# LN3's residual as rows on DVE, LN3 and LN4 moments on ACT, one product for the attention's numerator and denominator, and new instruction lists

## The chip, the cores and the metric

The kernel runs on one core of a Trainium2 chip. Its engines work side by side, each through its own list of instructions in order: PE (TensorE, matrix products), DVE (VectorE), ACT (ScalarE), POOL (GpSimd) and SP (SyncE, which here only starts DMAs). They meet only at semaphores. The metric is the device time of one execution in microseconds (us).

## The reference

The input is 8 x 1024 tokens of 128 numbers, in fp32. Every token goes through four blocks, each followed by a layer norm of the block's input plus its output.

```python
x = LN(x + L0_attn(x))   # linear attention, 16 heads of 8, over all tokens of a sequence, and inside it:
                         #   x1 = LN(x + attn(x)) * g1 + beta1           (LN1)
                         #   u  = LN(x1 + relu(x1 W1 + b1) W2 + b2) * g2 + beta2   (LN2), 128 -> 512 -> 128
                         # the outer norm, LN(x + u), is LN3
x = LN(x + tanh(x Wa Wb Wc + bias))          # LN4
x = LN(x + L1_attn(x))   # 16 x 16 softmax over the heads of ONE token, no mixing of tokens   (LN5)
x = LN(x + L1_ffn(x))    # the one of 8 experts with the largest gate, 128 -> 128 -> 128      (LN6/7)
```

In L0_attn, Q and K go through elu + 1, and a sequence's K'V (masked to its heads) and the sums of K are collected over all of its 1024 tokens before any token's result can be formed.

## The kernel before

The 8192 tokens are cut into 16 chunks of 512 (4 tiles of 128). A token-wise pipeline runs 24 steps; in step s each stage works on chunk s minus its lag: LAG_IN 0 (Q, K, V), LAG_MLP 2 (linear attention, LN1, MLP, LN2), LAG_TANH 3 (LN3, tanh, LN4), LAG_HEADS 4 (scores and softmax over heads), LAG_OUT 5 (weighting by the probabilities, LN5), LAG_GATE 6 (gate, choice and rank of the expert), LAG_ROUTE 8 (scatter of the rows to the expert's region). After the steps a table is built and 18 groups of expert tiles run; the change does not touch that part.

The order within a step is written out by hand as one list for each engine (the four functions named body), the same in each step. A wait holds everything behind it on its engine. The names that matter:

- PE: linear_attn forms the denominators (bank 5, 16 columns a tile) and the numerators (bank 0, 128 columns a tile) in two rounds of products with the same stationary operand; n2T_mm transposes LN2's result; s3_mm centres x and LN2's result and adds them in PSUM; o_sums adds up, for one tile, 16 transposes of weighted values that POOL made.
- DVE: heads_qk and heads_scores are two 128x2048 instructions a tile, eight in a step; softmax_top, softmax_sub, softmax_total and softmax_inv serve two tiles at a time; choose and places (every second step) pick the expert and the row; tanh_sum and tanh_moments make LN4's input and moments.
- POOL: weigh makes one tile's 16 weighted copies of V in four 128x512 instructions (16 in a step); probs divides the softmax of two tiles; rsqrt_of and rsqrt turn moments into 1/sqrt; scatter issues four indirect DMAs.
- ACT: all copies out of PSUM, exp, tanh, relu, and for LN1, LN2, LN3 and LN5 the squares with their sums (square) and the normalisation. Only LN4's moments come from DVE.

x is loaded once, transposed by the host, and kept for four chunks; s3_mm is its last reader. DVE's list in the steps reads:

```python
attn_den(st); attn_z(st); attn(st)
heads_qk(st, 0); heads_qk(st, 1); heads_scores(st, 0); heads_scores(st, 1)
heads_qk(st, 2); softmax_top(st, 0); softmax_sub(st, 0); heads_qk(st, 3)
softmax_total(st, 0); softmax_inv(st, 0); tanh_sum(st); tanh_moments(st)
heads_scores(st, 2); heads_scores(st, 3); softmax_top(st, 1); softmax_sub(st, 1)
elu_k(st); choose(st); places(st); kv_blocks(st); elu_q(st)
softmax_total(st, 1); softmax_inv(st, 1)
```

Of the kernel before, what the change touches and what calls it, by code (L numbers as in the profile page):

```python
# [12 lines left out]
P = 128  # L13
# [29 lines left out]
class Step:  # L43
# [39 lines left out]
def build(nc, t, out, routed):  # L83
    x_d = t["L0_attn_x"]
# [5 lines left out]
    with ExitStack() as ctx:  # L90
# [7 lines left out]
        kv_acc, o_acc = bank[6], bank[7]  # L98

# [7 lines left out]
        minus_one = sb("minus_one", [P, TILES])  # L107
# [24 lines left out]
        cols = sb("cols", [P, FF + 5])  # L132
        col_rows = sb("col_rows", [FF + 5, P])
# [15 lines left out]
        xT = [sb(f"xT{i}", [P, CHUNK]) for i in range(4)]  # L149
# [5 lines left out]
        kv = sb("kv", [P, P + HEADS])  # L155
# [8 lines left out]
        n2 = sb("n2", [P, CHUNK])  # L164
        uT = sb("uT", [P, CHUNK])
# [25 lines left out]
        sq_sum = {k: sb(f"sq_sum{k}", [P, TILES]) for k in (1, 2, 3, 5)}  # L191
        squared = {k: sem(f"squared{k}") for k in (1, 2, 3, 5)}
# [5 lines left out]
        stats = {k: sb(f"stats{k}", [P, TILES, 6]) for k in (4, 6, 7)}  # L198
        mean_var = {k: sb(f"mean_var{k}", [P, TILES, 2]) for k in (4, 6, 7)}
        minus_mean = {k: sb(f"minus_mean{k}", [P, TILES]) for k in (4, 6, 7)}  # L200
        var_eps = {k: sb(f"var_eps{k}", [P, TILES]) for k in norms}
        rstd = {k: sb(f"rstd{k}", [P, TILES]) for k in norms}
        shift = {k: sb(f"shift{k}", [P, TILES]) for k in (4, 6, 7)}
        stats_done = {k: sem(f"stats_done{k}") for k in (4, 6, 7)}
        eps_added = {k: sem(f"eps_added{k}") for k in norms}
        moments_ready = {k: sem(f"moments_ready{k}") for k in (4, 6, 7)}
        rstd_ready = {k: sem(f"rstd_ready{k}") for k in norms}
        shift_ready = {k: sem(f"shift_ready{k}") for k in (4, 6, 7)}
        normed = {k: sem(f"normed{k}") for k in range(1, 6)}
# [14 lines left out]
        gate_bank = bank[7][:, 0:TILES * EXPERTS]  # L224
        rank_bank = bank[7][:, 64:64 + (PAIR + 1) * EXPERTS]
# [15 lines left out]
        def slots_by_expert(a):  # L241
# [34 lines left out]
        x_in = [sem(f"x_in{i}") for i in range(4)]  # L276
# [14 lines left out]
        den_psum, den_ready, z_ready = sem("den_psum"), sem("den_ready"), sem("z_ready")  # L291
        num_psum, attn_ready = sem("num_psum"), sem("attn_ready")
        attnT_psum, attnT_ready = sem("attnT_psum"), sem("attnT_ready")
        s_psum = {k: sem(f"s_psum{k}") for k in (1, 2, 3, 5)}
        n1T_psum, x1T_ready = sem("n1T_psum"), sem("x1T_ready")
        h_psum, h_act = sem("h_psum"), sem("h_act")
        n2T_psum, uT_ready = sem("n2T_psum"), sem("uT_ready")
# [43 lines left out]
            for i, name in enumerate(("L0_ffn_bias", "L0_attn_g1", "L0_attn_beta1", "L0_attn_g2", "L0_attn_beta2"))]  # L341
# [12 lines left out]
        b1_col, tanh_col, g1_col, beta1_col, g2_col, beta2_col = (  # L354
            0, *(FF + i for i in range(5)))
# [11 lines left out]
        def _(sp):  # L367
            def load_x(st):
                c = st.s + 2
                if c < 2 or c >= chunks:  # L370
                    return

                if c >= 4:
                    sp.wait_ge(s_psum[3], c - 3)
                sp.dma_start(xT[c % 4][:], x_d[c]).then_inc(x_in[c % 4], 16)
# [11 lines left out]
            sp.dma_start(xT[1][:], x_d[1]).then_inc(x_in[1], 16)  # L387
            sp.wait_ge(kv_row_split, 5)
# [9 lines left out]
            for st in steps(chunks):  # L398
                load_x(st)
# [22 lines left out]
        def _(pe):  # L422
# [26 lines left out]
            pe.matmul(bank[3][:, 0:FF + 5], col_rows[:], ident[0:FF + 5, 0:FF + 5], is_transpose=True,  # L449
# [5 lines left out]
            mm(bank[7][0:1, 0:2 * P], bdown[:], wup[:], True, True).then_inc(prep_mm, 1)  # L455
# [7 lines left out]
            def wait_x(st):  # L463
                pe.wait_ge(x_in[st.buf(LAG_IN, 4)], 16 * (st.chunk(LAG_IN) // 4 + 1))

            def q_in(st):
                if not st.runs(LAG_IN):
                    return
                wait_x(st)

                st.after(pe, (normed[5], LAG_OUT), (h_act, LAG_MLP, 0, FF), (q_ready, LAG_IN, 1))
                mm(bank[2][:], row3("bq"), ones_bf[:], start=True)
                mm(bank[2][:], wq[:], xT[st.buf(LAG_IN, 4)][:], stop=True).then_inc(q_psum, 1)

            def k_in(st):
                if not st.runs(LAG_IN):
                    return
                wait_x(st)

                st.after(pe, (qk_ready, LAG_HEADS, 0, TILES), (uT_ready, LAG_TANH), (k_ready, LAG_IN, 1))  # L480
                mm(bank[4][:], ones_bf[:, 0:P], row3_by_tile("bk"), start=True)
                for j in range(TILES):
                    last = mm(tile(bank[4], j), tile(xT[st.buf(LAG_IN, 4)], j), wk[:], stop=True)
                last.then_inc(k_psum, 1)

            def v_in(st):
                if not st.runs(LAG_IN):
                    return
                wait_x(st)

                st.after(pe, (qk_ready, LAG_HEADS, 0, TILES, 1), (v_ready, LAG_IN, 1))
                mm(bank[1][:], ones_bf[:, 0:P], row3_by_tile("bv"), start=True)
                for j in range(TILES):
                    last = mm(tile(bank[1], j), tile(xT[st.buf(LAG_IN, 4)], j), wv[:], stop=True)
                last.then_inc(v_psum, 1)

            def kv_sums(st):
# [5 lines left out]
                if first and st.s >= 2:  # L503
                    pe.wait_ge(kv_ready, st.batch(LAG_IN))
                for j in range(TILES):
# [4 lines left out]
            def linear_attn(st):  # L510
# [9 lines left out]

                st.after(pe, (x3T_ready, LAG_TANH, 1), (den_ready, LAG_MLP, 1))
                for j in range(TILES):
                    last = mm(bank[5][:, j * HEADS:(j + 1) * HEADS], tile(q, j), kv[:, P:], start=j == 0, stop=True)
                last.then_inc(den_psum, 1)

                st.after(pe, (h_act, LAG_MLP, 1, FF))
                for j in range(TILES):
                    last = mm(tile(bank[0], j), tile(q, j), kv[:, 0:P], start=j == 0, stop=True)
                last.then_inc(num_psum, 1)

            def attnT_mm(st):
# [3 lines left out]
                turn4(bank[0], attn_tok).then_inc(attnT_psum, 1)  # L535

            def s1_mm(st):
# [3 lines left out]
                st.wait(pe, normed[2], LAG_MLP, before=1)  # L541
                mm(bank[3][:], ones_bf[:, 0:P], row3_by_tile("bo"), start=True)
                centre4(bank[3], xT[st.buf(LAG_MLP, 4)])
                for j in range(TILES):
                    last = mm(tile(bank[3], j), tile(attnT, j), wo[:], stop=True)
                last.then_inc(s_psum[1], 1)

            def x1T_mm(st):
# [3 lines left out]
                turn4(bank[0], n1).then_inc(n1T_psum, 1)  # L552

            def mlp_in(st, f):
                if not st.runs(LAG_MLP):
                    return
                if f == 0:
                    st.wait(pe, x1T_ready, LAG_MLP)
                    st.after(pe, (t_ready, LAG_TANH), (q_ready, LAG_IN, 1), (h_act, LAG_MLP, 1, FF))
                elif f >= 2:  # L560
                    st.wait(pe, h_act, LAG_MLP, per=FF, short=FF + 1 - f)
                mm(bank[2 if f % 2 == 0 else 0][:], w1[:, f * P:(f + 1) * P], x1T[:], True, True).then_inc(h_psum, 1)

            def mlp_out(st, f):

                if not st.runs(LAG_MLP):
                    return
                if f == 0:
                    mm(bank[3][:], ones_bf[:, 0:P], row3_by_tile("b2"), start=True)
                    centre4(bank[3], x1T)  # L570
                st.wait(pe, h_act, LAG_MLP, per=FF, short=FF - 1 - f)
                for j in range(TILES):
                    last = mm(tile(bank[3], j), tile(hT[:, f, :], j), w2[:, f, :], stop=f == FF - 1)
                if f == FF - 1:
                    last.then_inc(s_psum[2], 1)

            def n2T_mm(st):
                if not st.runs(LAG_TANH):
                    return
                st.wait(pe, normed[2], LAG_TANH)  # L580

                st.after(pe, (k_ready, LAG_IN, 1), (qk_ready, LAG_HEADS, 1, TILES))
                turn4(bank[4], n2).then_inc(n2T_psum, 1)

            def s3_mm(st):

                if not st.runs(LAG_TANH):
                    return
                st.after(pe, (den_ready, LAG_MLP), (x3T_ready, LAG_TANH, 1))
                centre4(bank[5], xT[st.buf(LAG_TANH, 4)], start=True)  # L590
                st.wait(pe, uT_ready, LAG_TANH)
                centre4(bank[5], uT, stop=True).then_inc(s_psum[3], 1)

            def x2T_mm(st):
# [3 lines left out]
                turn4(bank[5], x2).then_inc(x2T_psum, 1)  # L598

            def tanh_mm(st):  # L600
# [3 lines left out]

                st.after(pe, (q_ready, LAG_IN, 1), (normed[5], LAG_OUT, 1), (h_act, LAG_MLP, 1, FF))
# [997 lines left out]
```

## Time and profile before

| | |
|---|---|
| time, median of 3 runs | 784.15 us (784.14 to 785.46) |
| the profiled execution: its own time | 785.93 us |
| its span, first to last instruction | 784.1 us |
| PE busy | 660.5 us (84%) |
| DVE busy | 568.1 us (72%) |
| POOL busy | 576.4 us (74%) |
| ACT busy | 412.1 us (53%) |
| chain that ended last | PE 52%, POOL 20%, DVE 15%, issue 5%, ACT 5% |

Busy time is an average over very different stages: the start (to about 115 us), the steps in which all stages run (to about 500 us), the steps that run out (to about 660 us) and the experts (the rest). The chain that ended last is followed back from the last instruction, at each step to what released it.

### The profile page before, as it was taken

Reading aid. Unit: us, or ns where it says so; the run is one execution under the profiler, and the core shown is the slowest. Engines: PE = TensorE matmul, PEld = TensorE weight load, DVE = VectorE, ACT = ScalarE, POOL = GpSimd, SP = SyncE. Lnnn points to the kernel's source line nnn. Section 1 sums busy time; section 2 is a strip of 40 time slices with the busy share of each in tenths; the row PEclk is TensorE's granted clock in tenths of the full one; section 3 lists DMA queues with packets and bytes.
Section 4 is the critical chain, followed back from the end, with each engine's and each line's share of the span. In section 5 each row is a group of like instructions: output and inputs, shape, how many; then the busy total and the mean of one; then the engine's idle time right before and its main releaser. Section 6 shows DMA issues by size and latency. Waiting matters only on the chain.

```text
span 784.1 us, 14765 instructions
## 1 busy us (share of the span) xinstructions
PE 660.5 (84%) x4844; PEld 571.8 (73%) x4859; DVE 568.1 (72%) x1102; ACT 412.1 (53%) x1378; POOL 576.4 (74%) x648
## 2 busy tenths in 40 slices
PE   5788899999999999999999999999858450888860
PEld 3576778889798888988888898878756440777750
DVE  5211799687896989698698969878898505599991
ACT  1346666676667566665756667566642120144430
POOL 5011177869689888988889888899999964077774
PEclk9789999999999999999999999999998775799995
DMA  4100000000000000000000000000000001333310
GB/s 142 55 0 15 14 1 14 15 1 14 1 18 13 27 2 28 14 16 15 15 25 5 28 2 15 1 15 12 4 15 9 6 28 38 74 104 104 95 62 23
DMA packets 19318, 21.34 MB, mean 27 GB/s; under 512 B 4272, under 2 KB 14607, under 8 KB 19244
## 3 DMA queue, kind: packets, MB, share of 16 engines
q1 hardware_dynamic: 14124, 9.69, 4.8%
q0 software_dynamic: 5120, 10.70, 4.1%
q8 instruction: 41, 0.67, 0.4%
q14 instruction: 33, 0.27, 0.1%
HBM read 11.29 MB, written 9.58 MB: 27 GB/s over the span
## 4 chain that ended last, share of the span: by engine, by line
PE 52%; POOL 20%; DVE 15%; issue 5%; ACT 5%; SPq 1%; DMA 1%; POOLq 0%; ACTq 0%; DVEq 0%
PE bank L424 36%; PE bank L428 16%; POOL pv L1523 10%; POOL routed L1561 4%; POOL rstd L1497 2%; DVE stats L1399 2%; DVE pv L1379 1%; DVE qk L1393 1%; POOL prob L1505 1%; DVE qk L1174 1%; DVE root_sq L1425 1%; DVE root_fix L1427 1%; ACT x L802 1%; ACT x L912 1%; POOL out L1574 1%
## 5 line engine op out<-in xcount | busy, mean ns | idle before, releaser
L1523 POOL TENSOR_TENSOR pv<-prob,v_tok 128x512 f32<-128x512 f32 x256 | 290.8, 1164 | 2.5
L1174 DVE TENSOR_TENSOR qk<-bank,q_tok 128x2048 f32<-128x2048 f32 x64 | 146.2, 2286 | 20.2 <-ACT v_tok L931 20.1
L428 PE MATMUL bank<-ident,pv 128*128 128x128 f32 x1096 | 139.7, 281 | 7.3 <-POOL pv L1523 6.5
L1186 DVE TENSOR_REDUCE score<-qk 128x256 f32<-128x2048 f32 x64 | 142.6, 2270 | 0.0
L428 PEld LDWEIGHTS bank<-ident,pv 128*128 128x128 f32 x1096 | 128.1, 146 | 14.5 <-POOL pv L1523 7.9
L1574 POOL DMA_INDIRECT out<-pv,out_row x72 | 70.5, 979 | 45.6 <-ACT pv L1027 27.9
L1561 POOL DMA_INDIRECT routed<-x,dest x64 | 68.7, 1074 | 25.5 <-issue 17.4
L1494 POOL TENSOR_SCALAR var_eps<-sq_sum 128x4 f32<-128x4 f32 x64 | 14.9, 233 | 89.8 <-ACT n L802 52.5
L1497 POOL TENSOR_TENSOR rstd<-var_eps,minus_half 128x4 f32<-128x4 f32 x64 | 64.6, 1010 | 5.3
L424 PE MATMUL bank<-bias,ones_bf 128*128 128x512 bf16 (+2 forms) x176 | 61.7, 351 | 5.8 <-ACT x3T L921 2.7
L875 ACT ACTIVATE hT<-bank,cols 128x512 f32<-128x512 f32 x64 | 43.9, 687 | 36.3 <-PE bank L424 36.3
L424 PE MATMUL bank<-x1T,w 128*128 128x512 f32 x128 | 61.3, 603 | 0.1
L424 PE MATMUL bank<-w,hT 128*128 128x128 f32 x512 | 59.8, 275 | 0.0
L424 PEld LDWEIGHTS bank<-w,hT 128*128 128x128 f32 x512 | 58.5, 192 | 0.0
L930 ACT ACTIVATE q_tok<-bank 128x128 f32<-128x128 f32 x64 | 18.7, 292 | 68.0 <-PE bank L424 63.4
L1505 POOL TENSOR_TENSOR prob<-prob_e,inv_total 128x512 f32<-128x512 f32 x32 | 35.5, 1110 | 23.5 <-DVE inv_total L1224 23.1
L424 PE MATMUL bank<-w_qkv,x3T 128*128 128x384 f32 x128 | 52.6, 493 | 0.0
L802 ACT ACTIVATE n<-bank 128x128 f32<-128x128 f32 x128 | 33.7, 278 | 35.7 <-PE bank L424 35.7
L1027 ACT ACTIVATE pv<-bank,shift,rstd 128x128 f32<-128x128 f32 x72 | 27.1, 456 | 44.6 <-DVE shift L1432 44.6
L428 PE MATMUL bank<-ident,x 128*128 128x128 f32 x192 | 30.3, 282 | 18.4 <-ACT x L912 5.6
L802 ACT ACTIVATE x<-bank 128x128 f32<-128x128 f32 x128 | 33.7, 281 | 18.5 <-PE bank L424 18.5
L789 ACT ACTIVATE n<-bank,rstd 128x128 f32<-128x128 f32 x128 | 36.4, 367 | 11.4 <-POOL rstd L1497 11.4
(230 smaller groups left out, 1435.9 us busy)
## 6 DMA issues: line engine op xcount, KB each, us to landing
y<-routed SPq DMA_DIRECT2D x72, 66.0 KB
xT<-in_L_attn_x SPq DMA_DIRECT2D x16, 256.0 KB, 2.7
out<-pv,out_row POOLq DMA_INDIRECT x72, 2.2
ew<-in_L_ffn_W POOLq DMA_DIRECT2D x2, 512.0 KB, 4.8
routed<-x,dest POOLq DMA_INDIRECT x64, 2.3
routed<-zero_rows SPq DMA_DIRECT2D x1, 528.0 KB, 4.3
w<-in_L_attn_W POOLq DMA_DIRECT2D x2, 256.0 KB, 3.2
wt<-in_L_ffn_aux_weight POOLq DMA_DIRECT2D x2, 64.0 KB, 2.2
```

The source lines that it names most:

```text
L424: return pe.matmul(out_, lhsT, rhs, start=start, stop=stop, skip_group_check=True)
L428: return pe.matmul(out_, in_, ident[:], is_transpose=True, start=start, stop=stop, skip_group_check=True)
L789: last = act.activation(tile(dst, j), tile(src, j), ACT.Copy, scale=rstd[k][:, j:j + 1])
L802: last = act.activation(x4[:, st.buf(lag, 4), j, 0:P] if k == 5 else tile(dst, j), tile(src, j), ACT.Square, accum_out=sq_sum[k][:, j:j + 1])
L875: act.activation(hT[:, f, :], bank[2 if f % 2 == 0 else 0][:], ACT.Relu, bias=col(b1_col + f)).then_inc(h_act, 1)
L1174: dve.tensor_tensor(qk[j % 2][:].rearrange("p (h g d) -> p h g d", h=HEADS, g=HEADS), k_view.unsqueeze(1).broadcast_to([P, HEADS, HEADS, HD]),
L1186: dve.tensor_reduce(score[:, j, :], qk[j % 2][:].rearrange("p (a d) -> p a d", d=HD), AX.X, ALU.add).then_inc(score_ready, 1)
L1497: pool.tensor_tensor(rstd[k][:], var_eps[k][:], minus_half[:], ALU.pow).then_inc(rstd_ready[k], 1)
L1505: pool.tensor_tensor(prob[:, two, :].rearrange("p j (h g) -> p (j h) g", g=HEADS), prob_e[:, two, :].rearrange("p j (h g) -> p (j h) g", g ...
L1523: last = pool.tensor_tensor(pv[j][:, part * quarter * P:(part + 1) * quarter * P] .rearrange("p (g h d) -> p g h d", g=quarter, h=HEADS), ...
L1561: pool.indirect_dma_start(routed, bass.IndirectOffsetOnAxis(ap=dest[c // 2 % 2][:, at:at + 1], axis=0), x4[:, b, j, :], None).then_inc(sca ...
L1574: pool.indirect_dma_start(out_d, bass.IndirectOffsetOnAxis(ap=out_row[b][:, j:j + 1], axis=0), tile(result[b], j), None, bounds_check=n_ou ...
```

## The change

It changes the 24 steps and their preparation.

- LN2's result no longer goes through ACT, a transpose and a centring product. ln2_rows scales PSUM's rows by rstd and g2 on DVE, x_bias adds beta2 to a second copy of x (in rows, two buffers, loaded by SP), and ln3_sum adds both on DVE, with the row sums as a second output. n2T_mm, s3_mm, n2_act and uT_act go.
- LN3's and LN4's moments come from ACT: the mean from the row sums, then squares about the mean with their sums (moments). tanh_sum also becomes four instructions with row sums; DVE's tanh_moments goes.
- The 1/P and epsilon of a variance move from POOL to ACT (add_eps).
- One product with 144 columns a tile gives numerator and denominator; three tiles lie in bank 5, one in bank 3.
- The bias of Q goes into ACT's and DVE's instructions, that of V into kv_blocks; their two products go.
- PSUM banks are dealt out anew, rank_mm and places come one step later (LAG_RANK 7), scatter runs in each step, and all four lists are new. PE's o_sums and POOL's weigh stay as they are.

```diff
+            def moments(st, k, summed, src, dst):
+                st.wait(act, summed, LAG_TANH)
+                act.activation(minus_mean[k][:], row_sum[k][:], ACT.Copy, scale=-1.0 / P).then_inc(mean_ready[k], 1)
...
+                for j in range(TILES):
+                    last = act.activation(tile(dst, j), tile(src, j), ACT.Square, bias=minus_mean[k][:, j:j + 1],
+                                          accum_out=sq_sum[k][:, j:j + 1])
+                last.then_inc(squared[k], 1)
+                add_eps(st, k, LAG_TANH)
...
+            def x_bias(st):
+                rows_of = x_tok[c % 2][:].rearrange("p (j d) -> p j d", j=TILES)
+                dve.tensor_tensor(rows_of, rows_of, beta2_rows[:].unsqueeze(1).broadcast_to([P, TILES, P]), ALU.add
+                                  ).then_inc(xb_ready, 1)
+            def ln2_rows(st):
+                st.wait(dve, rstd_ready[2], LAG_MLP)
+                for j in range(TILES):
+                    last = dve.scalar_tensor_tensor(tile(u3, j), tile(bank[0], j), rstd[2][:, j:j + 1], g2_rows[:],
+                                                    ALU.mult, ALU.mult)
+            def ln3_sum(st):
+                for j in range(TILES):
+                    last = dve.scalar_tensor_tensor(tile(u3, j), tile(u3, j), 1.0, tile(x_tok[st.buf(LAG_TANH)], j),
+                                                    ALU.mult, ALU.add, accum_out=row_sum[3][:, j:j + 1])
+                last.then_inc(u3_ready, 1)
...
             def body(st):                      # DVE
+                softmax_inv(st.back(), 1)
+                ln3_sum(st)
                 attn_den(st)
                 attn_z(st)
                 attn(st)
                 heads_qk(st, 0)
                 heads_qk(st, 1)
+                places(st)
                 heads_scores(st, 0)
                 heads_scores(st, 1)
+                elu_q(st.back())
                 softmax_top(st, 0)
+                choose(st)
                 softmax_sub(st, 0)
+                tanh_sum(st)
                 softmax_total(st, 0)
                 softmax_inv(st, 0)
+                heads_qk(st, 2)
+                heads_qk(st, 3)
                 heads_scores(st, 2)
                 heads_scores(st, 3)
+                elu_k(st)
                 softmax_top(st, 1)
+                x_bias(st)
                 softmax_sub(st, 1)
                 kv_blocks(st)
+                ln2_rows(st)
                 softmax_total(st, 1)
...
             def body(st):                      # POOL
+                weigh(st, 0, LAG_OUT, (2, 3))
+                weigh(st, 1, LAG_OUT, (0, 1))
+                rsqrt_of(st.back(), 2, LAG_MLP)
+                weigh(st, 1, LAG_OUT, (2, 3))
                 probs(st, 1, LAG_OUT)
+                weigh(st, 2, LAG_OUT, (0, 1))
                 rsqrt_of(st, 3, LAG_TANH)
+                weigh(st, 2, LAG_OUT, (2, 3))
                 weigh(st, 3, LAG_OUT, (0, 1))
                 rsqrt_of(st, 1, LAG_MLP)
                 weigh(st, 3, LAG_OUT, (2, 3))
+                if st.runs(LAG_ROUTE):
                     scatter(st.chunk(LAG_ROUTE))
                 probs(st, 0, LAG_HEADS)
                 weigh(st, 0, LAG_HEADS, (0, 1))
+                rsqrt_of(st, 4, LAG_TANH)
                 rsqrt_of(st, 5, LAG_OUT)
```

PE's list becomes: x4T, qkv 0, linear_attn, o_sums 0, qkv 1, o_sums 1, attnT, rank, k_in, s1, gate, x2T, qkv 2, o_sums 2, tanh, qkv 3, x1T, o_sums 3, mlp_in 0 to 2, s5, mlp_in 3, mlp_out, v_in, x3T, q_in, kv_sums. On SP, chunk c of the transposed x waits for LN1's sum of chunk c - 3, and chunk c - 2 of the rows of x for ln3_sum of chunk c - 4; three 128x128 broadcasts of g2, beta2 and V's bias are loaded at the start.

## Rows read from the trace of the kernel before

**Rows 1.** Busy time of each engine (instructions) in eight whole steps; then PEclk, DMA.

```profile
218.58:497.50 278.92, 275.77 (x2095) 242.60 (x2101) 231.67 (x292) 183.38 (x640) 247.78 (x273) 1.00 0.05 16
```

**Rows 2.** Waits of POOL in the same stretch: us in total, times, longest.

```profile
POOL var_eps L1494 <- ACT x L802: 15.5, 16, 1.3
...
POOL prob L1505 <- DVE inv_total L1224: 2.8, 5, 0.6
```

**Rows 3.** Timeline of PE in one step: start us, us, instructions.

```profile
286.32 2.00 PE L424 MATMUL bank<-kv,qT 128*128 128x16 f32 x16
...
288.59 1.91 PE L428 MATMUL bank<-ident,pv 128*128 128x128 f32 x16
...
291.58 1.05 PE L424 MATMUL bank<-centre,xT 128*128 128x128 f32 x8
...
293.37 0.38 PE L424 MATMUL bank<-bias,ones_bf 128*128 128x512 bf16 x1
293.58 1.05 PE L424 MATMUL bank<-centre,xT 128*128 128x128 f32 x8
```

**Rows 4.** Timeline of POOL, 319 to 356 us.

```profile
319.22 0.20 POOL L1494 TENSOR_SCALAR var_eps<-sq_sum 128x4 f32<-128x4 f32 x1
319.50 1.01 POOL L1497 TENSOR_TENSOR rstd<-var_eps,minus_half 128x4 f32<-128x4 f32 x1
...
345.01 0.20 POOL L1483 TENSOR_TENSOR var_eps<-mean_var,eps 128x4 f32<-128x4 f32 x1
...
345.32 1.04 POOL L1486 TENSOR_TENSOR rstd<-var_eps,minus_half 128x4 f32<-128x4 f32 x1
```

**Rows 5.** Timeline of DVE, 319 to 356 us.

```profile
340.16 0.63 DVE L1279 TENSOR_TENSOR x_t<-x,t_tok 128x512 f32<-128x512 f32 x1
340.82 0.87 DVE L1286 BATCH_NORM_STATS2 stats<-x_t 128x6 f32<-128x128 f32 x4
...
342.02 4.45 DVE L1186 TENSOR_REDUCE score<-qk 128x256 f32<-128x2048 f32 x2
```

**Rows 6.** Timeline of all engines, 279.2 to 283 us.

```profile
279.31 4.49 POOL L1523 TENSOR_TENSOR pv<-prob,v_tok 128x512 f32<-128x512 f32 x4
...
279.65 0.89 DVE L1235 TENSOR_TENSOR gate_is<-gates,gate_top 128x64 f32<-128x64 f32 x1
...
280.57 1.09 DVE L1238 TENSOR_TENSOR gate_pref<-gate_is,prefer 128x64 f32<-128x64 f32 x1
...
281.95 0.82 DVE L1243 TENSOR_TENSOR chosen<-gate_pref,gate_first 128x64 bf16<-128x64 f32 x1
```

**Rows 7.** Timeline of all engines, 132.4 to 134.3 us.

```profile
132.46 0.35 DVE L1224 RECIPROCAL inv_total<-total 128x32 f32<-128x32 f32 x1
...
132.73 0.63 DVE L1279 TENSOR_TENSOR x_t<-x,t_tok 128x512 f32<-128x512 f32 x1
132.89 1.38 POOL L1505 TENSOR_TENSOR prob<-prob_e,inv_total 128x512 f32<-128x512 f32 x1 [4.21 <-DVE inv_total L1224]
```

**Rows 8.** Timeline of ACT, 319 to 356 us: four squares, then four normalisations.

```profile
346.35 0.28 ACT L802 ACTIVATE x<-bank 128x128 f32<-128x128 f32 x1
...
347.35 1.66 ACT L912 ACTIVATE x<-x_t,shift,rstd 128x128 f32<-128x128 f32 x4
```

**Rows 9.** Chain that ended last: first o_sums of steps 5 and 16.

```profile
114.94 2.84 PE bank L428 x24
...
497.50 2.62 PE bank L428 x24
```

**Rows 10.** The same chain near the end of the steps.

```profile
630.44 1.07 POOL routed L1561
...
640.68 1.05 POOL rstd L1497
...
647.18 0.23 DVE gate_is L1235
```

**Rows 11.** DMA issues: KB each, median us to landing.

```profile
xT<-in_L_attn_x SPq DMA_DIRECT2D x16, 256.0 KB, 2.7
```

More of the change, by code:

```diff
@@ L834, in q_neg_act @@
             def q_neg_act(st):
-                elu_neg(st, q_psum, bank[2], neg_q, q_neg, q_exp)
+                if not st.runs(LAG_IN):
+                    return
+                if st.s == 0:
+                    act.wait_ge(q_cols_ready, 2)
+                st.wait(act, q_psum, LAG_IN)
+                st.wait(act, q_exp, LAG_IN, before=1)
+                act.activation(neg_q[:], bank[2][:], ACT.Relu, bias=neg_bq[:, 0:1], scale=-1.0).then_inc(q_neg, 1)
             def q_exp_act(st):
@@ L840, in k_neg @@
             def k_neg(st):
-                elu_neg(st, k_psum, bank[4], neg_k, k_neg_done, k_exp)
+                if not st.runs(LAG_IN):
+                    return
+                st.wait(act, k_psum, LAG_IN)
+                st.wait(act, k_exp, LAG_IN, before=1)
+                act.activation(neg_k[:], bank[5][:], ACT.Relu, scale=-1.0).then_inc(k_neg_done, 1)
             def k_exp_act(st):
@@ L904, in tanh_act @@
                 st.wait(act, x2_t_ready, LAG_TANH, before=1)
-                act.activation(t_tok[:], bank[2][:], ACT.Tanh).then_inc(t_ready, 1)
-            def x3_act(st):
-                if not st.runs(LAG_TANH):
-                    return
-                st.wait(act, shift_ready[4], LAG_TANH)
-                for j in range(TILES):
-                    last = act.activation(tile(x3, j), tile(x2_t, j), ACT.Identity,
-                                          bias=shift[4][:, j:j + 1], scale=rstd[4][:, j:j + 1])
-                last.then_inc(normed[4], 1)
+                act.activation(t_tok[:], bank[0][:], ACT.Tanh).then_inc(t_ready, 1)
             def x3T_copy(st):
@@ new lines, in tanh_sum @@
+            def tanh_sum(st):
+                if not st.runs(LAG_TANH):
+                    return
+                st.wait(dve, t_ready, LAG_TANH)
+                st.wait(dve, normed[4], LAG_TANH, before=1)
+                for j in range(TILES):
+                    last = dve.scalar_tensor_tensor(tile(x2_t, j), tile(x2, j), 1.0, tile(t_tok, j), ALU.mult, ALU.add,
+                                                    accum_out=row_sum[4][:, j:j + 1])
+                last.then_inc(x2_t_ready, 1)
```

491 lines of the change are left out of this document (237 added, 254 removed).

## The prediction

> **What bounds the kernel now.** I read the page's 40 slices first. PE stands at 9 of 10 or more from slice 6 to slice 28, and all stages run from about slice 6 to slice 25. The chain of waits gives that stretch in steps: from step 5 to step 16 it takes 497.50 - 114.94 = 382.6 us, 34.78 us a step [rows 9]. The busy time in eight of these steps says who sets it: PE 34.5 of 34.87 us a step, POOL 31.0, DVE 29.0, ACT 22.9 [rows 1]. So a step is PE's work, at a granted clock of 1.00, the higher of its two levels (2.4 GHz). But POOL is close: it waits only (15.5 + 2.8) / 8 = 2.3 us a step [rows 2], and its other time is work or gaps between its own instructions, so POOL needs 34.87 - 2.29 = 32.6 us. After step 16 PE thins out and POOL sets the pace. The start and the experts hardly feel this change.
>
> The profiled execution took 785.93 us around its span of 784.1; the median of the runs is 784.15. I sum differences and put them on the median. Differences under 0.2% (1.6 us) count as none.
>
> **What PE loses.** The 16 instructions of linear_attn and n2T_mm take 288.59 - 286.32 = 2.27 us. The new product has 8 instructions of 144 columns; sixteen of mixed width took about 1.83, so I take 8 x 0.12 = 0.96. That saves 1.31. s3_mm goes: 293.37 - 291.58 = 1.79. Two bias products go, 0.21 each (293.58 - 293.37), 0.42 [rows 3]. In all 3.5 us: PE 31.0 a step.
>
> **POOL.** Four variances lose their scale and epsilon: 319.50 - 319.22 = 0.28 each, 1.12. LN4's two small operations go: 345.32 - 345.01 = 0.31 [rows 4]. LN3 gains a shift, about 0.28 by the same rows. POOL: 32.6 - 1.12 - 0.31 + 0.28 = 31.4.
>
> **ACT** loses uT, n2 and their waits and gains two sets of moments. Four squares with sums take 347.35 - 346.35 = 1.0, four instructions with a bias and a scale from SBUF 1.66 [rows 8]; squares about a mean lie between, 1.45 with their reads. With the mean ahead and the epsilon behind I take 2.2 us from row sum to variance. ACT ends near 25 us: no bound, but these 2.2 us are latency.
>
> **DVE without collisions.** Of its 29.0 us, choose holds avoidable time: gate_is, gate_pref and chosen take 0.89, 1.09 and 0.82 [rows 6], and gate_is took 0.23 at 647.18 [rows 10]. That is 2.1 us every second step, 1.05 a step; 27.9 remain, 28.2 with gaps of some 0.03 behind each dependent instruction. tanh_sum (0.66) and tanh_moments (1.20) go [rows 5]. ln3_sum and the new tanh_sum are 4 instructions of 128 columns each with a read of the accumulator. Four bn_stats of this size take 0.87, 0.20 apart [rows 5]; a read is at least nothing and at most the 0.25 that a square with its read takes on ACT [rows 8]. I take 0.08, near DVE's smallest: four small bn_aggr end 342.02 - 340.82 - 0.87 = 0.33 behind [rows 5]. So 1.1 us each (0.8 to 1.8). ln2_rows costs 0.87 by bn_stats, x_bias 0.63 by x_t [rows 5]. The second piece of den and of attn, and half of kv_blocks' extra instruction, some 0.3. DVE: 28.2 - 1.9 + 2.2 + 0.9 + 0.6 + 0.3 = 30.3.
>
> So far every engine is under 31.5, and a step would fall by over 3 us. The next part decides.
>
> **Where DVE and POOL collide.** Why did gate_is take 0.89? POOL was running four weigh instructions, 1.12 apart from 279.31, so one ends at 280.43, 281.56 and 282.68. gate_is ends at 280.54, gate_pref at 281.66, chosen at 282.77: each 0.1 behind such an end, however early it began [rows 6]. It goes the other way too: prob, as wide as those weigh instructions of 1.12, began 0.16 into x_t and took 1.38 [rows 7]. These DVE instructions read both operands from SBUF; heads_qk or elu, with one operand in PSUM, show none of this. So one of these engines waits for the other's instruction to end, and the two take turns. The old list gives few chances: softmax_sub(0) and tanh_sum fall into the scatter, softmax_sub(1) into a wait of POOL.
>
> The new list adds nine such DVE instructions a step. tanh_sum (4), choose and softmax_sub(0) stand where POOL scatters, which takes (640.4 - 630.4) / 2 = 5 us for four DMAs [rows 10]; I charge them nothing, and 1.05 if they miss it. ln3_sum stands right behind softmax_inv(1), whose end starts probs(1) on POOL some 0.1 later [rows 7]. So its first instruction gets through; the second waits for probs(1), the third and fourth for weigh instructions: 3 waits of about 0.97, 2.9 us. Below, this is nothing if the four get through together; above, a fourth wait, 3.9. x_bias and softmax_sub(1) meet weigh(1) and rsqrt 2: half a wait and a whole one, 1.6 (0 to 2.2). The masking product in kv_blocks, and in places the product and the row numbers, each every second step, 0.6 (0 to 1.5). DVE: 30.3 + 2.9 + 1.6 + 0.6 = 35.4 us a step.
>
> **A second loop says the same.** rsqrt 3 stands behind probs(1) and half of weigh(2). It needs u3's row sums and 2.2 us of ACT. If ln3_sum ends only with that second weigh, POOL waits these 2.2 us there, and x_bias and softmax_sub(1) push POOL by about 1: 31.4 + 2.2 + 1.0 = 34.6, plus 0.4 for the four small ones, 35.0. This loop can't hide the delay: softmax_inv(1) needs ln2_rows, which needs rsqrt 2, and POOL has only one half of weigh(1), 2.25 us, to run meanwhile.
>
> PE, at 31.0, then waits some 4 us a step, mostly at attnT_mm, with rank, k_in and s1 queued behind it. That costs nothing while DVE is later.
>
> **The sum.** Eleven steps at 35.4 in place of 34.78: +6.8. In steps 16 to 18, where POOL sets the pace, its new stall and pushes less its savings: about +1.3 each, +4. At the end, the old list scatters two chunks before LN5's last root: eight DMAs from 630.44, root at 640.68 [rows 10]. The new one scatters one; o_sums, oT, s5 and squares then make the root wait until about 635.8: -4.9. The start: ln3_sum and both moments lengthen the first chunk's chain by about what n2T, uT and s3 shorten it; 0. Together +5.9: **790 us**.
>
> SP: a load takes 2.7 us [rows 11]. Chunk c's transposed x is released by LN1's sum in step c - 1 and needed by k_in in step c, some 25 us later; the rows of x have most of a step. Each wait on SP holds only the loads behind it, released in the same order. 16 loads more cost nothing; without that cover, up to 2.7 a step. bc_in holds DVE's list once, in step 1, long after its three loads.
>
> **Rivals.** Chances in brackets.
>
> 1. Forecast: ln3_sum takes turns, DVE 35.4. Own range 783 to 797 (0.40).
>
> 2. The four instructions of ln3_sum keep POOL out together. Against it: POOL got in between gate_is and gate_pref, 0.03 apart [rows 6]; but those depend on one another, and these follow directly. Then DVE needs 30.3 + 0.5 + 1.6 + 0.6 = 33.0 and POOL 31.4 + 1.1 + 1.0 = 33.5 at most; at 32.9 a step, -1.9 x 11 = -21, the end -4.9, the run-out -1: 757 (0.27). It decides once ln3_sum's waits stay under 2.3 us in place of 2.9: then 11 steps at 34.86, the run-out and the end cancel.
>
> 3. They take turns, but the waits fall luckier (x_bias or softmax_sub(1) into a wait of POOL, a root that does not hold DVE): 1 us less a step, 34.4, -4, run-out +2, end -5: 777 (0.13). The three kinds of wait would then sum to 4.1 us in place of 5.1.
>
> 4. Additions with row sums run slower. No row has a scalar_tensor_tensor with both operands in SBUF and more than 4 columns. If it takes two cycles a column, each of the eight takes as long as one of 256 columns; by bn_stats' 0.20 and x_t's 0.66 for 512 [rows 5], 128 columns more cost 0.15, so 8 x 0.15 = 1.2 a step on DVE. That is 36.6 a step: 11 x 1.2 = 13 more over the steps and 2 in the run-out: 805 (0.20). The Trainium skill has this rule: Vector Engine (DVE) Microarchitecture Reference, section 7, says that an instruction of this kind with two SBUF sources that are not bf16 has half the throughput, since no port is left for the accumulator. The trace neither shows nor excludes it.
>
> PE staying the bound, at 31.0, is not a rival of its own: POOL alone needs 31.4.
>
> Cases 2 and 3 are faster, case 4 slower; of case 1's range 0.31 is slower, 0.07 within 0.2% and 0.02 faster. So faster 0.42, same 0.07, slower 0.51. The range, 757 to 805, leaves out half of case 2 and a third of case 4.
>
> **What would show it.** Right: PE idle by 3 to 4 us a step; three of four ln3_sum instructions about 1.1 us long, ending 0.1 to 0.2 after a POOL instruction; POOL waiting some 2 us a step for ACT ahead of LN3's root; choose's three at 0.23; LN5's last root right behind four DMAs. Wrong: ln3_sum's four within 1.3 us (case 2), or at 0.4 each with no POOL instruction beside them (case 4); x_bias at 0.63; a step under 34 us.

## The result, and the profile after

The changed kernel takes 763.42 us (median of 4, 762.67 to 763.96) where the kernel before took 784.81 beside it: a ratio of 0.9719, 95% interval 0.9696 to 0.9742. It is faster by 2.8%; the forecast was 790, slower. The time lies in the range (757 to 805), between the second rival (757) and the third (777). The profiled execution has a span of 762.1 us against 784.1.

Where the 22.0 us of span come from, by marks in both traces (before, after):

| mark | before | after | gained since the mark above |
|---|---|---|---|
| attn_tok of chunk 3 starts | 114.78 | 116.41 | -1.6 |
| attn_tok of chunk 15 starts, 12 steps later | 529.35 | 512.57 | 18.4 |
| first DMA of the scatter ahead of LN5's last root | 630.44 | 611.73 | 1.9 |
| first read of y by the experts | 664.0 | 639.8 | 5.5 |
| end | 784.1 | 762.1 | -2.2 |

So the steps gave it: 1.53 us each. The -1.6 at the start is no finding: c0_after, the same kernel once more, has its mark at 115.04. The -2.2 is taken up under e3_two_scatters. Busy time of each engine in eight whole steps, from one LN2 root on POOL to that eight steps later (the columns are PE, PEld, DVE, ACT, POOL, then PEclk), answers to [rows 1]:

```profile
238.76:505.49 266.73, 253.28 (x1847) 212.28 (x1846) 260.59 (x407) 199.06 (x717) 244.38 (x234) 1.00 0.07 23
```

A step is 266.73 / 8 = 33.34 us against 34.87. PE has 31.7 of it, DVE 32.6, POOL 30.5, ACT 24.9. No engine but DVE is nearly full, and yet the chain that ended last is POOL 46%, DVE 23%, PE 13%: it passes between POOL and DVE. The waits of POOL and PE in the same eight steps (us in total, times, longest; [rows 2] has POOL's before):

```profile
POOL rstd L1519 <- ACT var_eps L793: 11.0, 8, 1.4
...
PE bank L449 <- DVE attn_tok L1173: 6.5, 8, 1.0
PE bank L445 <- ACT attnT L888: 2.4, 5, 1.2
```

POOL waits once a step, 1.38 us, ahead of LN3's root. The chain in one step shows what POOL waits for (start us, us, what):

```profile
338.77 1.43 POOL rstd L1519
...
340.49 0.86 DVE u L1193 x3
341.35 0.60 DVE total L1267
...
342.25 2.82 DVE u L1203 x8
...
345.09 0.21 ACT minus_mean L814
...
345.39 0.24 ACT x L819
...
347.07 0.31 ACT var_eps L793
...
347.44 1.01 POOL rstd L1519
```

L1519 at 338.77 is LN2's root, L1193 ln2_rows, L1203 ln3_sum, the ACT lines LN3's moments, L1519 at 347.44 LN3's root. From root to root it takes 8.67 us; POOL's own instructions in between fill 7.3. In the other 24.7 us of the step POOL waits for no other engine. The timeline of ln3_sum on DVE, with POOL's instructions in the same 3 us:

```profile
342.25 0.35 DVE L1203 SCALAR_TENSOR_TENSOR u<-u,x_tok 128x128 f32<-128x128 f32 x1
...
342.52 1.13 DVE L1203 SCALAR_TENSOR_TENSOR u<-u,x_tok 128x128 f32<-128x128 f32 x1
...
343.59 0.28 DVE L1203 SCALAR_TENSOR_TENSOR u<-u,x_tok 128x128 f32<-128x128 f32 x1
...
343.80 1.25 DVE L1203 SCALAR_TENSOR_TENSOR u<-u,x_tok 128x128 f32<-128x128 f32 x1
```

```profile
342.41 1.10 POOL L1531 TENSOR_TENSOR prob<-prob_e,inv_total 128x512 f32<-128x512 f32 x1
343.59 2.47 POOL L1549 TENSOR_TENSOR pv<-prob,v_tok 128x512 f32<-128x512 f32 x2
```

Two of the four wait a whole instruction of POOL, not three: the second for prob, the fourth for the first weigh. The third got in at 343.59, between prob, which ended at 343.51, and POOL's next instruction, which reads prob and started at 343.59; the pair of weigh instructions takes 2.47 where it takes 2.28 when left alone.

This is the settled pattern, in every step from 242 us on. In three of the four steps before it in which the two meet (at 113.86, 145.45 and 210.38) POOL had come to prob first and stood waiting for softmax_inv(1). There only one of the four waits, and ln3_sum takes 1.72 us in place of 2.8.

The end of the steps answers to [rows 10]. One scatter, then LN5's last root, as forecast (idle time before and its releaser in brackets):

```profile
611.73 1.05 POOL L1584 DMA_INDIRECT routed<-x,dest  x1 [0.17 <-issue]
...
617.59 1.04 POOL L1519 TENSOR_TENSOR rstd<-var_eps,minus_half 128x4 f32<-128x4 f32 x1 [1.01 <-ACT var_eps L793]
```

### The profile page after: what moved, and what is told of

It is laid out like the page before. It is cut to its first block, busy times and chain, and to the rows that moved or that the text cites. A ratio compares the mean times of both kernels' runs of the same rounds, so it can differ in the third digit from the quotient of the medians.

```text
span 762.1 us, 14258 instructions
## 1 busy us (share of the span) xinstructions
PE 619.8 (81%) x4379; PEld 518.7 (68%) x4379; DVE 621.4 (82%) x1336; ACT 447.0 (59%) x1538; POOL 566.7 (74%) x567
## 4 chain that ended last, share of the span: by engine, by line
POOL 46%; DVE 23%; PE 13%; issue 9%; ACT 6%; DMA 1%; SPq 0%; POOLq 0%; ACTq 0%; DVEq 0%
POOL pv L1549 25%; PE bank L445 10%; POOL rstd L1519 9%; POOL routed L1584 7%; DVE u L1203 5%; ACT x L819 3%; PE bank L449 3%; POOL prob L1531 2%; DVE u L1193 2%; DVE stats L1435 2%; DVE qk L1227 2%; DVE pv L1415 1%; DVE qk L1429 1%; DVE total L1267 1%; DVE root_sq L1461 1%
## 5 line engine op out<-in xcount | busy, mean ns | idle before, releaser
L1549 POOL TENSOR_TENSOR pv<-prob,v_tok 128x512 f32<-128x512 f32 x256 | 295.6, 1182 | 2.5
L1519 POOL TENSOR_TENSOR rstd<-var_eps,minus_half 128x4 f32<-128x4 f32 x80 | 86.8, 1085 | 91.5 <-ACT var_eps L793 91.3
L1227 DVE TENSOR_TENSOR qk<-bank,q_tok 128x2048 f32<-128x2048 f32 x64 | 142.5, 2265 | 2.9 <-ACT v_tok L931 2.9
L1584 POOL DMA_INDIRECT routed<-x,dest x64 | 66.4, 1038 | 20.0 <-issue 17.3
L445 PE MATMUL bank<-bias,ones_bf 128*128 128x384 bf16 (+2 forms) x160 | 56.2, 351 | 21.7 <-DVE qk L1227 8.1
L901 ACT ACTIVATE hT<-bank,cols 128x512 f32<-128x512 f32 x64 | 41.6, 679 | 6.4 <-PE bank L445 6.4
L445 PEld LDWEIGHTS bank<-bias,ones_bf 128*128 128x128 bf16 x160 | 16.0, 100 | 36.3 <-issue 17.2
L940 ACT ACTIVATE prob_e<-score 128x512 f32<-128x512 f32 x32 | 20.3, 636 | 32.5 <-DVE score L1259 32.5
L1203 DVE SCALAR_TENSOR_TENSOR u<-u,x_tok 128x128 f32<-128x128 f32 x64 | 37.7, 640 | 0.1
L445 PEld LDWEIGHTS bank<-x1T,w 128*128 128x128 f32 x128 | 22.5, 196 | 21.8 <-issue 13.8
```

The lines of the kernel that those rows point to most:

```text
L445: return pe.matmul(out_, lhsT, rhs, start=start, stop=stop, skip_group_check=True)
L901: act.activation(hT[:, f, :], h_bank[f][:], ACT.Relu, bias=col(b1_col + f)).then_inc(h_act, 1)
L1203: last = dve.scalar_tensor_tensor(tile(u3, j), tile(u3, j), 1.0, tile(x_tok[st.buf(LAG_TANH)], j), ALU.mult, ALU.add, accum_out=row_sum[3] ...
L1227: dve.tensor_tensor(qk[j % 2][:].rearrange("p (h g d) -> p h g d", h=HEADS, g=HEADS), k_view.unsqueeze(1).broadcast_to([P, HEADS, HEADS, HD]),
L1519: pool.tensor_tensor(rstd[k][:], var_eps[k][:], minus_half[:], ALU.pow).then_inc(rstd_ready[k], 1)
L1549: last = pool.tensor_tensor(pv[j][:, part * quarter * P:(part + 1) * quarter * P] .rearrange("p (g h d) -> p g h d", g=quarter, h=HEADS), ...
```

## The experiments

All ratios are to the kernel before, run beside each; the step is the distance from attn_tok of chunk 5 to that of chunk 15, divided by ten (34.60 in the kernel before). c0_after repeats the changed kernel; it ran beside e5, e6 and e7, and the other runs compare with it by their ratios to the kernel before.

| run | median us | ratio, 95% interval | us a step |
|---|---|---|---|
| c0_after | 761.45 | 0.9687 (0.9648 to 0.9727) | 33.22 |
| e1_sum_psum | 743.57 | 0.9461 (0.9400 to 0.9522) | 31.81 |
| e2_bias_moved | 762.87 | 0.9690 (0.9650 to 0.9730) | 33.20 |
| e3_two_scatters | 765.32 | 0.9717 (0.9679 to 0.9756) | 33.23 |
| e4_choose_late | 772.57 | 0.9817 (0.9778 to 0.9856) | 33.88 |
| e5_root_later | 763.98 | 0.9717 (0.9678 to 0.9757) | 33.26 |
| e6_no_gap | 765.27 | 0.9729 (0.9676 to 0.9781) | 33.21 |
| e7_psum_bias | 741.68 | 0.9426 (0.9384 to 0.9468) | 31.61 |
| e8_before_less_pe | 783.73 | 0.9955 (0.9931 to 0.9979) | 34.40 |
| e9_ln4_dve | 771.86 | 0.9816 (0.9775 to 0.9856) | 33.92 |
| e10_q_twice | 764.04 | 0.9720 (0.9679 to 0.9761) | 33.23 |
| e11_root_bias | 762.58 | 0.9686 (0.9653 to 0.9719) | 33.03 |

**c0_after.** 

> The changed kernel itself, unaltered, as the control for the other three of this set: 0.972 of the kernel before, 762 to 764 us.

 Measured were 0.969 and 761.45, 0.6 us under the expected range.

**e1_sum_psum: ln3_sum without its collisions.**

```diff
-    dve.scalar_tensor_tensor(tile(u3, j), tile(bank[0], j), rstd[2][:, j:j + 1], g2_rows[:], ...)
+    dve.scalar_tensor_tensor(tile(bank[0], j), tile(bank[0], j), rstd[2][:, j:j + 1], g2_rows[:], ...)
...
-    dve.scalar_tensor_tensor(tile(u3, j), tile(u3, j), 1.0, tile(x_tok[...], j), ...)
+    dve.scalar_tensor_tensor(tile(u3, j), tile(bank[0], j), 1.0, tile(x_tok[...], j), ...)
```

PE's three later users of the bank wait for u3_ready in place of t3_ready, and DVE's wait for LN3's last normalisation moves from ln2_rows to ln3_sum. 

> LN2's rows are written back to their PSUM bank, and ln3_sum reads them there, so that only one of its operands comes from SBUF. Theory A (the step of the changed kernel is a loop: LN2's root, ln2_rows, ln3_sum with two waits for POOL, moments on ACT, LN3's root): the four take some 0.35 us each and none waits, 1.2 us in place of 2.8; POOL's wait of 1.38 ahead of LN3's root goes, a step falls from 33.34 to about 32.0 us, the kernel to 745 to 750 us. Rival B (DVE's and POOL's plain work sets the step, the waits of ln3_sum are hidden): under 0.2 us a step, 761 to 765. Rival C (any two-operand instruction of DVE takes turns with POOL, PSUM or not): ln3_sum stays at 2.8 us, 763.

Theory A, with more gained than it said: 31.81 us a step and 743.57 us lie just under its 32.0 and 745 to 750. The timeline of DVE, and POOL in the same stretch:

```profile
364.46 0.23 DVE L1203 SCALAR_TENSOR_TENSOR u<-bank,x_tok 128x128 f32<-128x128 f32 x1
...
364.61 0.29 DVE L1203 SCALAR_TENSOR_TENSOR u<-bank,x_tok 128x128 f32<-128x128 f32 x1
...
364.82 0.28 DVE L1203 SCALAR_TENSOR_TENSOR u<-bank,x_tok 128x128 f32<-128x128 f32 x1
...
365.03 0.28 DVE L1203 SCALAR_TENSOR_TENSOR u<-bank,x_tok 128x128 f32<-128x128 f32 x1
```

```profile
364.62 1.06 POOL L1531 TENSOR_TENSOR prob<-prob_e,inv_total 128x512 f32<-128x512 f32 x1
365.75 2.28 POOL L1549 TENSOR_TENSOR pv<-prob,v_tok 128x512 f32<-128x512 f32 x2
367.99 1.01 POOL L1519 TENSOR_TENSOR rstd<-var_eps,minus_half 128x4 f32<-128x4 f32 x1
```

With one operand in PSUM all four run during prob and neither side waits: 0.86 us in place of 2.81. POOL goes from weigh into LN3's root without idle time. So the two waits cost DVE 1.95 us a step, and 1.41 of it comes back in the step.

**e2_bias_moved.**

```diff
                 tanh_sum(st)
+                x_bias(st)
...
-                x_bias(st)
                 softmax_sub(st, 1)
```

> x_bias moves from in front of softmax_sub(1), where POOL weighs, to behind tanh_sum, where POOL scatters. Theory A: x_bias takes 0.63 us in place of 1.05, LN2's root on POOL is not pushed from 1.0 to 1.45, and the loop through that root is 0.45 us shorter: 33.34 to 32.9 us a step, 756 to 759 us in all. Rival B: softmax_sub(1) takes over the wait that x_bias had (it stands at the same place of POOL's list), nothing changes: 762 to 765.

Rival B. x_bias does fall to 0.69 (0.98 on the mean in the changed kernel), but softmax_sub(1) now stands where x_bias stood and pushes LN2's root as before, and in every second step DVE then waits for that root:

```profile
371.62 0.80 DVE L1259 TENSOR_TENSOR score<-score,top 128x512 f32<-128x512 f32 x1
371.83 1.46 POOL L1519 TENSOR_TENSOR rstd<-var_eps,minus_half 128x4 f32<-128x4 f32 x1
...
373.32 0.87 DVE L1193 SCALAR_TENSOR_TENSOR u<-bank,rstd,g_rows 128x128 f32<-128x128 f32 x3 [0.90 <-POOL rstd L1519]
```

Here a shorter instruction on DVE alone is worth nothing.

**e5_root_later.**

```diff
-                rsqrt_of(st, 3, LAG_TANH)
                 weigh(st, 2, LAG_OUT, (2, 3))
+                rsqrt_of(st, 3, LAG_TANH)
```

> LN3's root moves behind the second half of weigh(2) on POOL, so that POOL has 2.25 us more of work to cover the latency of ln3_sum and ACT; DVE's list, with the two waits of ln3_sum, is as in the changed kernel. Theory A (the step is the loop through that root): POOL's wait of 1.38 goes; then DVE is next, which has only some 0.5 to 0.7 us a step without work, and tanh_sum meets a later t_tok: 32.6 to 33.0 us a step, 755 to 760 us. Rival B (POOL is held by LN3's root wherever it stands, since the root sets tanh, LN4 and so the next step): 762 to 766. Rival C (POOL's work alone is the bound once the wait is gone): 31.95 a step, 745 to 749.

Rival B's time, with no gain. POOL's wait ahead of LN3's root is gone, and two others come in its place (POOL, the stretch from 230 to 500 us):

```profile
POOL rstd L1519 <- ACT var_eps L793: 7.1, 8, 0.9
POOL prob L1531 <- DVE inv_total L1277: 4.3, 4, 1.1
```

The 7.1 are ahead of LN1's root now; the 4.3 are for softmax_inv(1), which DVE reaches too late in every second step. 11.4 us in place of 11.0. So POOL's stall alone was not the bound either: without it POOL waits for DVE, and DVE for POOL (3.6 us for LN2's root) and for t_tok (3.0). This run also holds one half of the next run's argument. In the steps in which POOL came to prob before DVE was done with softmax_inv(1), the order of ln3_sum was: two pass, the third waits for prob, the fourth slips in ahead of weigh:

```profile
345.43 0.23 DVE L1203 SCALAR_TENSOR_TENSOR u<-u,x_tok 128x128 f32<-128x128 f32 x1
...
345.59 0.29 DVE L1203 SCALAR_TENSOR_TENSOR u<-u,x_tok 128x128 f32<-128x128 f32 x1
...
345.80 1.14 DVE L1203 SCALAR_TENSOR_TENSOR u<-u,x_tok 128x128 f32<-128x128 f32 x1
...
346.87 0.28 DVE L1203 SCALAR_TENSOR_TENSOR u<-u,x_tok 128x128 f32<-128x128 f32 x1
```

```profile
345.60 1.19 POOL L1531 TENSOR_TENSOR prob<-prob_e,inv_total 128x512 f32<-128x512 f32 x1 [1.08 <-DVE inv_total L1277]
346.87 3.55 POOL L1549 TENSOR_TENSOR pv<-prob,v_tok 128x512 f32<-128x512 f32 x3
```

**e6_no_gap.**

```diff
-                weigh(st, 1, LAG_OUT, (2, 3))
+                weigh(st, 1, LAG_OUT, (2,))
                 probs(st, 1, LAG_OUT)
+                weigh(st, 1, LAG_OUT, (3,))
                 weigh(st, 2, LAG_OUT, (0, 1))
```

> POOL's second half of weigh(1) is cut in two and its last quarter put behind probs(1): the instruction behind probs(1) no longer depends on it. Theory A (DVE gets in only where POOL's next instruction has to wait for the one before, as weigh(2) has to wait for probs(1) in the changed kernel, and the third instruction of ln3_sum used that gap): three of the four now wait, ln3_sum takes 3.7 to 4.0 us in place of 2.8, LN3's root comes some 0.8 us later, 34.0 to 34.3 us a step, 771 to 777 us. Rival B (DVE gets two instructions for each of POOL's, whatever POOL runs): ln3_sum stays at 2.8 us, 762 to 766.

By its numbers this is rival B: 765.27 us, and 2.66 us for ln3_sum. The longer step of theory A did not come, since POOL's list met DVE's at another point. POOL now waits for softmax_inv(1) in each step (1.09 us), comes to prob only as ln3_sum begins, and two instructions are through before it. But the same start as in e5, with an instruction behind prob that does not have to wait for it, ends in the other way. The fourth waits too, in each of the fourteen steps in which the two meet:

```profile
343.42 0.23 DVE L1203 SCALAR_TENSOR_TENSOR u<-u,x_tok 128x128 f32<-128x128 f32 x1
...
343.57 0.29 DVE L1203 SCALAR_TENSOR_TENSOR u<-u,x_tok 128x128 f32<-128x128 f32 x1
...
343.78 1.14 DVE L1203 SCALAR_TENSOR_TENSOR u<-u,x_tok 128x128 f32<-128x128 f32 x1
...
344.86 1.23 DVE L1203 SCALAR_TENSOR_TENSOR u<-u,x_tok 128x128 f32<-128x128 f32 x1
```

```profile
343.58 1.19 POOL L1531 TENSOR_TENSOR prob<-prob_e,inv_total 128x512 f32<-128x512 f32 x1 [1.09 <-DVE inv_total L1277]
344.74 3.48 POOL L1549 TENSOR_TENSOR pv<-prob,v_tok 128x512 f32<-128x512 f32 x3
```

Here POOL's next instruction starts 0.03 before prob ends (344.74 and 344.77); in e5, where it has to wait for prob, 0.08 behind the end (346.87 and 346.79), and the fourth instruction of ln3_sum starts in that gap. So the mechanism of theory A holds, though its count of waits and its time were wrong: when one DVE instruction has waited for POOL's, whether a second one gets in behind it goes by whether POOL's next instruction has to wait for the one before. "Two for each of POOL's", rival B's reason, does not fit, since here the third and the fourth each wait for one.

**e11_root_bias: e2 and e5 together.** 

> Both moves together that brought nothing alone: LN3's root behind the second half of weigh(2), and x_bias behind tanh_sum. Theory A (with LN3's root late, DVE's work holds every second step and the move of x_bias takes 0.4 us from it): 32.7 to 33.0 us a step, 755 to 760 us. Rival B (each of the two still meets a wait of the other engine: softmax_sub(1) pushes LN2's root, DVE waits for that root, POOL for inv): 33.1 to 33.3, 761 to 765.

 Rival B, or nearly: 0.19 us a step. The waits move from one engine to the other once more (DVE waits 4.0 us for t_tok and 3.6 for LN2's root in the stretch from 230 to 500 us, POOL 7.0 for LN1's root).

**e7_psum_bias: e1 and e2 together, the fastest.** 

> LN2's rows in their PSUM bank, as in the run e1, and x_bias behind tanh_sum, as in e2. Theory A (with LN3's wait gone, POOL's own work is the step, 31.8 us, of which DVE's x_bias pushes a weigh by some 0.45 in every second step, and softmax_sub(1) pushes LN2's root as before): 31.5 to 31.7 us a step, 2 to 4 us under e1. Rival B (PE, at 31.1 us of work a step, and its waits take over): the time of e1, 741 to 746.

 0.20 us a step under e1, as theory A has it; the intervals of the two ratios overlap, so the step carries this, not the time. It computes what the kernel before computes, and beats both.

**e4_choose_late.**

```diff
-                choose(st)
                 softmax_sub(st, 0)
...
                 softmax_sub(st, 1)
+                choose(st)
                 kv_blocks(st)
```

> choose moves from POOL's scatter to between softmax_sub(1) and kv_blocks, where POOL weighs. Theory A: three of its instructions take 0.8 to 1.1 us in place of 0.23 in every second step, and 2 to 3 us of it stand in the loop ahead of ln2_rows: some 1.1 us more a step, 773 to 780 us. Rival B (collisions off DVE's own path cost nothing, DVE has 0.45 us a step to spare): 763 to 766.

Some 10 us over the control and 0.66 us a step, just under A's range (773 us, 1.1 a step). Two of the three products of choose collide again, not three (groups by line, mean ns in the last but one column), and POOL waits 11.9 us in four times for softmax_inv(1):

```profile
L1291 DVE TENSOR_TENSOR gate_pref<-gate_is,prefer 128x64 f32<-128x64 f32 x4 | 4.2, 1060 | 0.1
...
L1296 DVE TENSOR_TENSOR chosen<-gate_pref,gate_first 128x64 bf16<-128x64 f32 x4 | 3.3, 822 | 0.1
L1288 DVE TENSOR_TENSOR gate_is<-gates,gate_top 128x64 f32<-128x64 f32 x4 | 0.9, 225 | 0.1
```

**e9_ln4_dve**: tanh_sum is one addition again, with bn_stats and bn_aggr behind it; ACT's moments(4) go, POOL adds epsilon and negates the mean. 

> One part of the change undone: LN4's moments come from four bn_stats and bn_aggr on DVE again, and two small operations on POOL, in place of tanh_sum's row sums and ACT. Theory A (DVE and POOL both have next to nothing to spare in the changed kernel): DVE gets about 1.0 us a step more, POOL 0.3, the step 0.8 to 1.3 us longer, 772 to 779 us. Rival B (the extra work falls into POOL's scatter, where DVE's instructions pass freely, and ACT's latency of 2.2 us ahead of LN4's root goes): 761 to 765.

 Some 10 us over the control, 0.70 us a step: theory A, just under its range (772 us, 0.8 a step). That LN4's moments are ACT's is worth this much.

**e3_two_scatters**: the order of the last scatters as before. 

> The old order of the last scatters is put back: eight DMAs ahead of LN5's last root, and none in the next step. Theory A (the prediction's term of 4.9 us): LN5's last root starts some 5 us later, 766 to 769 us. Rival: the scatter that is put off has to be paid elsewhere in the tail, so that the order makes no difference: 762 to 764.

 From the first DMA to LN5's last root:

```profile
610.72 1.05 POOL L1587 DMA_INDIRECT routed<-x,dest  x1 [0.17 <-issue]
...
620.64 1.04 POOL L1519 TENSOR_TENSOR rstd<-var_eps,minus_half 128x4 f32<-128x4 f32 x1
```

9.92 us against 5.85 in the control (610.41 to 616.26); the last DMA of the scatters starts 4.89 later (639.20 against 634.31), and the span is 3.2 longer (763.9 against 760.7). Theory A by the trace; the time, 765.32, lies between its range and the rival's.

Why not the whole 4.89? The experts' first read of y starts 4.89 later as well (643.39 against 638.50), but from there to the end this profile takes 120.5 us and the control's 122.2. The difference lies in the 12 us behind PE's first product on y (PE busy, granted clock, DMA share, GB/s; first the control, then e3):

```profile
642.44:654.44 12.00, 10.65 (x55) 0.53 0.30 75
647.49:659.49 12.00, 10.66 (x70) 0.71 0.35 78
```

In both the clock comes out of the run-out at its lower level, 0.50 (1.2 GHz), and is back at 1.00 (2.4 GHz) by the end of the stretch, in e3 earlier. All profiled executions fall into these two kinds, by this mean clock: at 0.71 or more it is 116.4 to 116.6 us from that product to the end (the kernel before, e1, e2, e3, e4, e7, e8, e9, e11), at 0.55 or less 118.1 to 118.4 (the changed kernel, c0, e5, e6, e10). So 1.8 of the -2.2 in the table of marks go with the clock in the experts' stage; what sets the time of its rise is not shown.

**e8_before_less_pe: the kernel before, without the biases bq and bv and their two products.** 

> The kernel before, with the bias products of q and v left out (the biases bq and bv are left out of the computation): 0.42 us less of PE a step and nothing else. Theory A (PE's work sets a step of the kernel before, as the prediction's first part says): 34.87 falls to about 34.45 us a step, 0.994 of before, some 4 to 5 us. Rival B (POOL or DVE holds the step, PE only keeps up): under 1 us.

 A gain of 0.45% (0.21 to 0.69), some 3.5 us, and 0.20 us a step, both under A's numbers: PE was the bound, but only half of what is taken from it comes back. PE's longest wait between 230 and 500 us says where a quarter went (us in total, times, longest; first the kernel before, then e8):

```profile
PE bank L424 <- DVE chosen L1243: 2.7, 4, 0.7
PE bank L424 <- DVE chosen L1241: 3.6, 4, 0.9
```

In every second step PE's rank products wait for the last instruction of choose, and in e8 0.22 us longer, 0.11 a step. So choose, which its collisions made 2.1 us longer, held PE in the kernel before for some 0.34 us a step.

**e10_q_twice: q_in makes its product twice.** 

> The changed kernel with the q product made twice: 0.6 us more of PE a step (four granted passes of 128x512 at the clock of 1.00), nothing else. Theory A (PE no longer sets the step: it has some 1.7 us a step idle): 760 to 765 us. Rival (PE is still the bound through its order of work): 0.5 us or more a step, 767 or more.

 The products add 0.86 us (1.88 for four instructions, 1.02 for two), more than the 0.6 expected. Theory A: not 0.01 us a step. PE is no bound in the changed kernel.

## Why the prediction was wrong

**The step that failed** is the count in "Where DVE and POOL collide": "its first instruction gets through; the second waits for probs(1), the third and fourth for weigh instructions: 3 waits of about 0.97, 2.9". The size of a wait was right, 0.97 (1.95 for two), the number was two. The prediction let the two engines take turns instruction by instruction and missed that weigh(2) reads what probs(1) writes, so that the third instruction gets in between them. e6 against e5 shows this. The prediction's own condition for the other sign, waits under 2.3 us, was met by 1.95, and so was one of its signs of being wrong, a step under 34 us. The count alone turns the sign: one wait less makes 34.45 us a step of the forecast's 35.4, where the kernel before takes 34.78. It does not make the whole gain: it is 0.95 of the 2.8 us by which the sum for DVE lies over the 32.6 measured, and the other terms follow.

**The sum on DVE** was 30.3 + 5.1 = 35.4. Collisions measured: ln3_sum 1.95; x_bias and softmax_sub(1) 0.8 in place of 1.6 (means of 0.98 and, over both pairs, of 0.92 between 230 and 500 us, against 0.68 alone for either); the small ones 0.8 in place of 0.6 (place and x took 0.95 and 1.03 in every second step, 0.2 alone). Together some 3.5, under rival 3's 4.1 too. DVE's work without them is 32.6 - 3.5 = 29.1, some 0.9 less than forecast without its gaps. The two sums with accumulators took some 0.9 each in place of 1.1, but ln2_rows took 1.13 in place of 0.87; the rest I can't name.

**The second loop** had the right form and the wrong stall. 31.4 of POOL's work, 2.2 of stall and 1.4 of pushes gave 35.0; measured are 1.38 of stall, since ln3_sum ends one wait earlier, and pushes of 0.87: 0.45 of LN2's root (1.45 in place of 1.0) and 0.42 of weigh (148.36 us busy in the eight steps, 144.97 before). That leaves 31.1 of the 33.34 for POOL's own work and gaps. ACT's 2.2 us were 2.3 (345.09 to 347.38). With 33.34 in place of 35.4 the sum of the prediction is 11 x (33.34 - 34.78) - 4.9 = -20.7, and 763.4 us without a term for the run-out. That this meets the measured time to 0.1 us is luck: by the marks the steps, the run-out and the end gave 25.8, and the start and the experts took 3.8 back.

**PE** was forecast at 31.0 and idle for 3 to 4; it is 31.7 and idle for 1.7. That it stops being the bound was right (e10). That it was the bound before was right in the main, but the 0.42 of e8 brought 0.20: 0.11 went into PE's wait for choose, which the prediction did not count among its bounds, and where the rest went is open.

**The run-out** was forecast at +4 and came to -1.9. The same stall and pushes were charged there as in the steps, too high by the same count: three steps, each 35.0 - 33.34 = 1.7 shorter, make about -1. That this is the cause is argued; no run separates it.

**The end** was right: -4.9 forecast, 5.5 gained between the marks, 4.07 of it by e3 at the root and 4.89 at the last scatter.

**Choose** lost its collisions (0.22 to 0.23 for the three), as forecast; e4 gives the price of the old place.

**Rival 2** had the nearer time, 757, but not the mechanism: the four instructions of ln3_sum did not keep POOL out together.

**Rival 4**, additions with row sums at half the rate, falls. tanh_sum, with both operands in SBUF and with POOL in its scatter:

```profile
359.62 0.28 DVE L1213 SCALAR_TENSOR_TENSOR x_t<-x,t_tok 128x128 f32<-128x128 f32 x1
...
359.82 0.28 DVE L1213 SCALAR_TENSOR_TENSOR x_t<-x,t_tok 128x128 f32<-128x128 f32 x1
```

Each takes 0.28 and the next starts 0.2 later, with the read of the accumulator; the same additions with one operand in PSUM take 0.28 in e1. The trace does not bear out the rule of the Trainium skill (Vector Engine (DVE) Microarchitecture Reference, section 7) for this shape.

**What remains open.** That the step is a loop over both engines is shown by e1 (shorter on both: -1.41), e2 and e5 (an edit on one engine's list: nothing), e4 and e9 (DVE longer: +0.66 and +0.70). Which single chain holds e11, where waits of 0.5 to 0.9 stand on both engines, was not settled.

## What to carry to other kernels

Where two engines take turns, count the waits by laying both lists of instructions side by side, and look at each border between two instructions of the other engine: in these runs, where the second read what the first wrote, one more instruction of DVE got in. Where two engines hand work to each other once a step, shortening one alone moves the wait to the other; look for an edit that shortens the stretch both share, as here one operand left in PSUM. When a forecast's sign hangs on one count, try the count that is one less, and give the other sign the larger chance if that count already crosses the line.

## What the runs showed of the hardware

- An addition with one operand in PSUM ran beside POOL's prob and weigh without a wait on either side (0.28; prob 1.06, two weigh 2.28). The same addition with both operands in SBUF took up to 1.25 with its wait.
- It takes no second operand to wait: the in-place tensor_scalar on x, 128x8 in SBUF, took 1.03 us beside weigh (0.17 with POOL idle, at 625.72). The reduction from SBUF that ran beside weigh (total, 128x512, at 341.27) took 0.68, as it did everywhere.
- The read of an accumulator on DVE takes 0.08, but a sum of 128 columns with its read starts only some 0.21 behind the one before; four take 0.86 in e1.
- A DVE instruction that gets in pushes POOL's next one by some two thirds of its own length: one of 0.68 makes LN2's root 1.45 in place of 1.01, one of 0.28 a pair of weigh 2.47 in place of 2.28.
